# Attention and feed-forward part of a layer as one program, with the mask written into the scores' bank by VectorE

**Profile.** How to read it: one execution, slowest core, us unless ns; L and a number is a source line. 1 busy time by engine, 2 the same in 40 slices (tenths; PEclk the granted TensorE clock), 3 DMA queues, 4 the chain that set the end, 5 groups by cost and what they waited for, 6 DMA issues and landing times. The chain is left out here.

```text
span 1707.8 us, 37777 instructions
## 1 busy us (share of the span) xinstructions
PE 1627.3 (95%) x14847; PEld 897.0 (53%) x14911; DVE 1373.0 (80%) x2103; ACT 1257.8 (74%) x2154; POOL 1135.7 (66%) x941
## 2 busy tenths in 40 slices
PE   8979999999999999999999999999999998499998
PEld 7935555555555555555555555555555553266665
DVE  4658888888888888888888888888888886389997
ACT  2258888888888888888888888888888886422221
POOL 0148777877787777778777877787777777133332
PEclk9999999999999999999999999999999999699999
DMA  7100010001000001000100001000000000512221
GB/s 262 38 32 26 14 32 2 26 14 32 2 26 14 32 2 29 18 26 2 38 28 6 14 26 32 2 13 27 1 2 2 2 2 2 160 63 81 81 75 50
DMA packets 23771, 56.83 MB, mean 33 GB/s; under 512 B 6968, under 2 KB 7480, under 8 KB 22320
## 3 DMA queue, kind: packets, MB, share of 16 engines
q1 hardware_dynamic: 23600, 54.44, 9.8%
HBM read 45.50 MB, written 8.93 MB: 32 GB/s over the span
## 5 line engine op out<-in xcount | busy, mean ns | idle before, releaser
L551 PE MATMUL banks<-hT,w_q 128*128 128x512 f16 x2048 | 548.5, 380 | 8.7 <-ACT banks L921 3.7
L632 PE MATMUL banks<-o_hl,w_o 128*128 128x512 f16 x2048 | 548.4, 382 | 8.4 <-DVE o_hl L762 6.2
L921 ACT ACTIVATE banks<-banks,ratios 128x512 f32<-128x512 f32 x768 | 503.7, 664 | 64.6 <-PE banks L551 55.9
L931 ACT ACTIVATE banks<-banks,ratios 128x512 f32<-128x512 f32 x768 | 482.2, 660 | 59.6 <-PE banks L632 56.6
L835 POOL TENSOR_TENSOR q_f<-q_f,q_sin 128x1024 f32<-128x1024 f32 x128 | 301.5, 2355 | 93.9 <-DVE q_sin L717 93.9
L632 PEld LDWEIGHTS banks<-o_hl,w_o 128*128 128x128 f16 x2048 | 179.0, 98 | 279.8 <-issue 56.9
L717 DVE TENSOR_TENSOR q_sin<-banks,rope_q 64x1024 f32<-64x1024 f32 x256 | 312.8, 1222 | 8.2 <-POOL q_f L835 2.5
L551 PEld LDWEIGHTS banks<-hT,w_q 128*128 128x128 f16 x2048 | 188.6, 98 | 239.8 <-ACT banks L921 39.1
L708 DVE TENSOR_SCALAR banks<-banks,ratios 128x512 f32<-128x512 f32 x192 | 145.0, 755 | 95.8 <-PE banks L566 95.7
L578 PE MATMUL banks<-w_v,hT 128*128 128x128 f16 x3072 | 193.9, 220 | 0.0
L578 PEld LDWEIGHTS banks<-w_v,hT 128*128 128x128 f16 x3072 | 178.1, 98 | 21.7 <-issue 0.2
(11 more groups left out here) (125 smaller groups left out, 1933.5 us busy)
## 6 DMA issues: line engine op xcount, KB each, us to landing
codes<-in_codes SPq DMA_DIRECT2D x40, 512.0 KB, 3.7
accT<-in_xT SPq DMA_DIRECT2D x8, 1024.0 KB, 13.7
x_f<-in_x SPq DMA_DIRECT2D x32, 256.0 KB, 2.9
out<-res SPq DMA_DIRECT2D x32, 256.0 KB, 2.0
v_s<-in_v_scales SPq DMA_DIRECT2D x8, 256.0 KB, 4.5
hT<-aggb_rows SPq DMA_DIRECT2D x1, 2048.0 KB, 14.2
hT<-in_base_T SPq DMA_DIRECT2D x1, 1024.0 KB, 6.4
aggw_rows<-agg_sb SPq DMA_DIRECT2D x1, 512.0 KB, 2.7
```

The costliest lines, as they stand in the source:

```text
L551: mm = pe.matmul(banks[:, tile], w.q[:, n[2], kt * RF * HD + tile * HD:kt * RF * HD + (tile + 1) * HD], hT[:, kt, hp, t0:t0 + CHUNK], star ...
L632: mm = pe.matmul(o_bank(tile), w.o[:, p[2], h * D + tile * P:h * D + (tile + 1) * P], o_hl[:, op, h], start=h == 0 and op == 0, stop=op == ...
L921: act.activation(banks[:, tile], banks[:, tile], ACT.Copy, scale=w.ratios[:, n[0], tile, kt:kt + 1]).then_inc(q_scaled[tile], 1)
L931: act.activation(o_bank(tile), o_bank(tile), ACT.Copy, scale=w.ratios[:, p[0], RF + tile, h:h + 1]).then_inc(o_scaled[tile], 1)
```

**Old kernel.**

- median time of 3 runs: 1705.14 us (1704.52 to 1706.52)
- time of the profiled execution: 1709.64 us
- span of the profiled execution: 1707.8 us
- TensorE busy (matmul): 1627.3 us, 95%
- VectorE busy: 1373.0 us, 80%
- ScalarE busy: 1257.8 us, 74%
- GpSimd busy: 1135.7 us, 66%
- mean granted TensorE clock: 0.987 of full speed

**Task.**

```
def reference(x, cond_128, fside_S_0, ...):
    # conv: grouped 1-d convolution over the features, plus a context of cond_128 and a bias
    x = x + attention(conv(x, cond_128, ...), q_codes, q_scales, ...)   # 8 key heads, 32 query heads of 128,
                                                                        # RoPE, causal mask, softmax, output projection
    # cond2: per block a 32x32 matrix and a bias, mixed from 8 by a softmax over an MLP of cond_128
    y = cond2(x, cond_128, ...)                                         # einsum('boi,bih->boh', agg_w, x) + agg_b
    # ffn: base product, and the 2 best of 28 LoRA experts (rank 8) by a gate, their weights a softmax
    x = x + base(y) + lora(y)
```

**Patch.** The attention and the feed-forward program become one. After 64 rounds of the body the remaining rounds are written out by hand, with the feed-forward operations of the first four tiles set between the output projections of the last two steps; the other 28 tiles follow in the old order within a tile. The feed-forward products are unchanged in shape; the gate product, the mixed tile and the transposed LoRA values have one PSUM bank each now, where the first two had two. The weights of the feed-forward part are split into f16 halves during the convolution (new operations on ScalarE and VectorE there), stored to device memory, and loaded during the last key head into chunks of hT, which is now laid out by chunks, as each is read for the last time. The scale tables are made over ten rounds of the convolution instead of in one. From the second step on, VectorE copies the mask into the scores' bank (`write_mask`) in place of the matmul, and takes the four low halves of the values in another order. Loops of the third program that ran as hardware loops are unrolled.

```diff
+        def agg_lows(m):
+            dve.wait_ge(agg_hi, 1)
+            cols = slice(512 * m, 512 * (m + 1))
+            dve.scalar_tensor_tensor(out=agg_hl[:, 1, cols], in0=agg_sb[:, cols], scalar=FSCALE, in1=agg_hl[:, 0, cols],
+                                     op0=ALU.mult, op1=ALU.subtract).then_inc(agg_low, 1)
+
+        def f_lows(m):
+            _, _, parts, cols = f_pieces[m]
+            hi, lo = (f_hl[parts, m % 2, part, 0:cols] for part in range(2))
+            dve.wait_ge(f_hi, m + 1)
+            dve.scalar_tensor_tensor(out=lo, in0=f_src[parts, m % 2, 0:cols], scalar=FSCALE, in1=hi, op0=ALU.mult,
+                                     op1=ALU.subtract).then_inc(f_low, 1)
...
+            if n in (10, 11):
+                agg_lows(n - 10)
+            if 12 <= n < 18 + NKV // 2:
+                tables(n - 12)
+            if 23 <= n < 23 + len(f_pieces):
+                f_lows(n - 23)
...
+            if t == 6:
+                act.wait_ge(agg_done, 2)
+                act.activation(agg_hl[:, 0], agg_sb[:, 0:S * S], ACT.Copy, scale=FSCALE).then_inc(agg_hi, 1)
+            if 19 <= t < 19 + len(f_pieces):
+                m = t - 19
+                _, _, parts, cols = f_pieces[m]
+                act.wait_ge(f_loaded[m % 2], 16 * (m // 2 + 1))
+                if m >= 2:
+                    act.wait_ge(f_stored[m % 2], 16 * (m // 2))
+                act.activation(f_hl[parts, m % 2, 0, 0:cols], f_src[parts, m % 2, 0:cols], ACT.Copy, scale=FSCALE).then_inc(f_hi, 1)
...
+    part = [hT[:, ch].rearrange("p k a t -> p (k a t)") for ch in range(CHUNKS)]
+    base = part[0].rearrange("p (h k n) -> p h k n", h=2, k=KT)
+    gl = part[1][:, 0:2 * KT * GL].rearrange("p (h k n) -> p h k n", h=2, k=KT)
+    lb = part[1][0:EH, 2 * KT * GL:2 * KT * GL + 4 * D].rearrange("p (h m n) -> p h m n", h=2, m=2)
+    mixw = hT[:, 2:4].rearrange("p c k a t -> p (c k a t)").rearrange("p (h t o) -> p h t o", h=2, o=P)
+    aggb = hT[:, 4:6].rearrange("p c k a t -> p (c k a t)").bitcast(F32)
+    x_f = hT[:, 6:8].rearrange("p c k a t -> p (c k a t)").bitcast(F32).rearrange("p (t d) -> p t d", d=D)
...
-        sp.wait_ge(mixw_zeroed, 1)
-        for b in range(TB):
-            sp.dma_start(mixw_f[b * S:(b + 1) * S, :, b * S:(b + 1) * S],
-                         aggw_rows.rearrange("(t b) (i o) -> b i t o", b=TB, i=S)[b]).then_inc(ffn_loaded, 16)
-        for dst, src in ((base_f, a["base_T"]), (gl_f, a["gl_T"]), (lb_f, a["lb_T"]),
-                         (aggb, aggb_rows.rearrange("b s -> (b s)").partition_broadcast(P))):
-            sp.dma_start(dst, src).then_inc(ffn_loaded, 16)
-        sp.wait_ge(ffn_loaded, 16 * (TB + 4))
+
+        def wait_chunk(ch):
+
+            for tile in range(RF):
+                sp.wait_ge(q_psum[tile], KT * (STEPS - CHUNKS + ch + 1))
+            sp.wait_ge(k_psum, KT * (STEPS - CHUNKS + ch + 1))
+            sp.wait_ge(v_psum, STEPS - CHUNKS + ch + 1)
+
+        x_rows = a["x"].rearrange("(t p) l -> t p l", p=P)
+        out_rows = out.rearrange("(t p) l -> t p l", p=P)
+
+        def load_x(t):
+            sp.dma_start(tile_of(t), x_rows[t]).then_inc(x_loaded[t % XTILES], 16)
+
+        def store(t):
+            sp.wait_ge(res_done, t + 1)
+            sp.dma_start(out_rows[t], res[:, t % 2]).then_inc(out_stored[t % 2], 16)
+
+        sp.dma_start(iota[:], a["iota"].partition_broadcast(P)).then_inc(iota_loaded, 16)
+        wait_chunk(0)
+        sp.dma_start(base, rows.base).then_inc(base_loaded, 16)
+        wait_chunk(1)
+        sp.dma_start(gl, rows.gl).then_inc(gl_loaded, 16)
+        sp.dma_start(lb, rows.lb).then_inc(lb_loaded, 16)
+        sp.wait_ge(mixw_zeroed, 2)
+        for h in range(2):
+            for b in range(TB):
+                sp.dma_start(mixw[b * S:(b + 1) * S, h, :, b * S:(b + 1) * S],
+                             rows.aggw[:, h].rearrange("(t b) (i o) -> b i t o", b=TB, i=S)[b]).then_inc(mixw_loaded, 16)
+        wait_chunk(5)
+        sp.dma_start(aggb, rows.aggb.rearrange("b s -> (b s)").partition_broadcast(P)).then_inc(aggb_loaded, 16)
...
                 pe.wait_ge(sc_read, at(i))
-
-                pe.wait_ge(out_ready[2], at(i))
-            pe.matmul(s_bank, w.ident_b[:], w.mask_b[:].rearrange("p n s -> p (n s)"), start=True, stop=False,
-                      skip_group_check=True)
+                pe.wait_ge(mask_written, at(i))
+            if at(i) == 0:
+                pe.matmul(s_bank, w.ident_b[:], w.mask_b[:].rearrange("p n s -> p (n s)"), start=True, stop=False,
+                          skip_group_check=True)
...
+        values(PRIOR, range(TB))
+        project_v(LAST, 0)
+        project_v(LAST, 1)
+        transpose_acc(0)
+        output(PRIOR, 0, 0)
+        output(PRIOR, 1, 0)
+        transpose_acc(1)
+        output(PRIOR, 0, 1)
+        output(PRIOR, 1, 1)
+        scores(LAST)
+        output(PRIOR, 0, 2)
+        output(PRIOR, 1, 2)
+        transpose_acc(2)
+        output(PRIOR, 0, 3)
+        mix(0)
+        output(PRIOR, 1, 3)
+        output(PRIOR, 2, 0)
+        output(PRIOR, 3, 0)
+        output(PRIOR, 2, 1)
+        gate_lora(0)
+        output(PRIOR, 3, 1)
+        output(PRIOR, 2, 2)
+        mix(1)
+        output(PRIOR, 3, 2)
+        transpose_acc(3)
+        output(PRIOR, 2, 3)
+        base_out(0)
+        output(PRIOR, 3, 3)
+        lora_transpose(0)
+        gate_lora(1)
+        values(LAST, (0, 1))
+        mix(2)
+        transpose_acc(4)
+        lora_out(0)
+        values(LAST, (2, 3))
...
+        for t in range(4, TILES):
+            gate_lora(t)
+            if t + 1 < TILES:
+                mix(t + 1)
+            if t + 3 < TILES:
+                transpose_acc(t + 3)
+            lora_out(t - 1)
+            base_out(t)
+            lora_transpose(t)
+        lora_out(TILES - 1)
...
+        def write_mask(i):
+
+
+            if at(i):
+                dve.wait_ge(sc_read, at(i))
+
+                dve.wait_ge(out_ready[2], at(i))
...
         def body(n, i, p):
             if i:
                 turn_cos(i, 1)
                 turn_sin(i, 1)
             if p:
+                out_low(p, 3)
                 out_low(p, 2)
-                out_low(p, 3)
+                out_low(p, 1)
                 out_low(p, 0)
-                out_low(p, 1)
             if n:
                 scale_k(n, 0)
+            if i:
+                write_mask(i)
+            if n:
                 scale_k(n, 1)
             if i:
                 scores_T(i)
...
+        turn_cos(LAST, 1)
+        turn_sin(LAST, 1)
+        out_low(PRIOR, 3)
+        out_low(PRIOR, 2)
+        out_low(PRIOR, 1)
+        out_low(PRIOR, 0)
+        write_mask(LAST)
+        add_x(0)
+        add_x(1)
+        scores_T(LAST)
+        softmax_max(LAST)
+        add_x(2)
+        add_out(PRIOR, 0)
+        add_bias(0)
+        add_out(PRIOR, 1)
+        softmax_sum(LAST)
+        softmax_inverse(LAST)
+        softmax_T(LAST)
+        gate_first(0)
+        add_bias(1)
+        gate_second(0)
+        add_out(PRIOR, 2)
+        add_x(3)
+        add_out(PRIOR, 3)
+        lora_low(0)
+        gate_first(1)
+        out_low(LAST, 0)
+        out_low(LAST, 1)
+        add_bias(2)
+        gate_second(1)
+        out_low(LAST, 2)
+        out_low(LAST, 3)
+        add_x(4)
+        finish(0)
...
+        for t in range(4, TILES):
+            gate_first(t)
+            if t + 1 < TILES:
+                add_bias(t + 1)
+            gate_second(t)
+            if t + 3 < TILES:
+                add_x(t + 3)
+            finish(t - 1)
+            lora_low(t)
+        finish(TILES - 1)
...
+            if g == NKV - 1:
+                if ch in (3, 4):
+                    for tile in range(RF):
+                        pool.wait_ge(q_psum[tile], KT * at(i))
+                    pool.wait_ge(k_psum, KT * at(i))
+                    pool.wait_ge(v_psum, at(i))
+                    pool.memset(part[ch - 1].bitcast(F32), 0.0).then_inc(mixw_zeroed, 1)
+                return
```

More of the change, by code:

```diff
@@ L57, in layer @@
         accT = ctx.enter_context(nc.sbuf_tensor("accT", [P, NT, TOKENS], F32))
-        hT = ctx.enter_context(nc.sbuf_tensor("hT", [P, KT, 2, TOKENS], F16))
-        w_ctx = ExitStack()
-        w = HeadWeights(nc, w_ctx)
+        hT = ctx.enter_context(nc.sbuf_tensor("hT", [P, CHUNKS, KT, 2, CHUNK], F16))
+        w = HeadWeights(nc, ctx)
         with ExitStack() as c1:
[L62 to L67, removed]
+            prepare_and_convolve(nc, c1, a, bank, accT, hT, w, rows)
+        attention_and_ffn(nc, ctx, a, banks, accT, hT, w, rows, out)
 class HeadWeights:
@@ L143, in make_rope, with prepare_and_convolve @@
         return ins
[L146 to L159, removed]
+def prepare_and_convolve(nc, c, a, bank, accT, hT, w, rows):
     def sb(name, shape, dt=F32):
@@ L170, in sem, with sems @@
         return c.enter_context(nc.semaphore(name))
+    def sems(name, n):
+        return [sem(f"{name}{m}") for m in range(n)]
```

(241 more changed lines are left out.)

504 lines of the change are left out of this document (201 added, 303 removed).

**Outcome.** The edit saved 2.8% of the run time.

The changed kernel takes 1657.28 us (median of 4 runs, 1656.8 to 1658.53), the kernel before 1704.96 us beside it: a ratio of 0.972, 95% interval 0.9703 to 0.9737. That is 47.7 us less; 1658 us was predicted.

What follows compares the result with a forecast made beforehand. TensorE was taken to set the pace in the attention steps, with about 36 us lost between attention and feed-forward. Gains of 14 + 34 - 1 = 47 us took 1705 to 1658 us, range 1640 to 1678 us.

Steps and rivals of the forecast that it cites:

- The mask: Attention steps: 63 of 64 matmuls opening the scores' bank go, 0.229 us each, about 14 us on TensorE's path.
- VectorE's copy: Attention steps: a copy of 512 columns, at most about 0.77 us, fits VectorE's 3.4 us idle per step.
- The junction: Attention's end to feed-forward start: about 36 us lost to drain, clearing, loads, splits and low clock; 34 us won.
- The tiles behind it: Feed-forward part: the remaining 28 tiles keep their 6.51 us each.
- The convolution: Convolution part: it gets the splitting of the weights and may lose about 1 us.
- The slower case: Copy whole on scores' path, 49 us against 14; interleaved order stalls, 15 us of junction won: 1725 us; slower: chance 0.04.

**Why the prediction was right.**

The forecast was 1658 us, from 14 us for the mask and 34 us for the place where attention gives way to the feed-forward part (the junction), less 1 us in the convolution; the kernel takes 1657.28 us. The main cause of the gain is that junction: from the 63rd reading of the scores to the fifth tile the profiled execution went from 103.6 to 67.8 us, 35.8 us of the 47.7 us by which the medians differ. The mechanism was right there and for the mask. That the sum came out within 1 us was luck: two terms that the forecast had too small or left out cancelled.

- **The mask.** The forecast priced 63 matmuls of 512 columns at 0.229 us each, as the feed-forward part issues them, and took them to lie on the path because TensorE was busy for 491.67 of 500 us. That held. With the matmul put back in the changed kernel the 62 steps took 12.1 us longer (1669.32 against 1657.28 us in all); with the copy done alone in the kernel before they took 13.0 us less (1692.79 against 1705.69 us in all). The steps of the changed kernel are 14.0 us shorter in sum; the 1 to 2 us beyond the mask come from the other edits in the steps, and no run here tells which.
- **VectorE's copy.** The forecast let it fit into 3.4 us of idle time per step, and it did: 0.68 us of copy lie in the wait for the second product of the keys, which is 1.34 us with the matmul and 0.75 us with the copy. VectorE's busy time in a stretch of 500 us rose from 418.27 to 435.60 us, and it cost little: a step gained 0.20 to 0.21 us of the 0.229 us priced.
- **The junction.** The forecast read 36 us lost there, from TensorE's idle time and its low granted clock between 1440 and 1500 us, and counted 34 of them won; up to the fifth tile it is 35.8 us. (Its windows give 24.7 us of work at full clock, so 35 us lost.) With the weights split and loaded early but all tiles after the attention the kernel took 1676.57 us: 17.1 us of the 35.8 come with the weights in place (and x loaded earlier, in one program), and 18.7 us from filling the drain with tiles. I had expected, before that run, 16 and 24 us.
- **The tiles behind it.** The forecast said that the remaining tiles keep their 6.51 us, from the distance of two neighbouring ones. In the kernel before every second tile took 6.84 us, with a mean of 6.67 us; in the changed kernel all take 6.51 us. From the fifth tile to the end this is 4.4 us that the forecast put at nothing. It is there in every kernel here with the merged program, also with all tiles after the attention, and in none with the three programs. The traces point to the hardware loops of ScalarE and GpSimd, unrolled by the change; no run unrolls them alone.
- **The clock in the junction.** In the kernel before the granted clock was 0.83, 0.71 and 0.69 of full speed in three windows of 20 us in which TensorE was busy for 13.90, 8.43 and 10.36 us. With all tiles after the attention it was 0.86 from 1417 to 1477 us, and with the tiles between the projections 0.97. Twelve products that take 1.46 us at the full 2.4 GHz took 2.70 us after the gaps, at a granted clock of 0.50, which is 1.2 GHz. So some of what filling the gaps brings is the clock; its share was not separated. The Trainium skill, "TensorE: Matmul & The Clock Gate" (Part 1, the HAM clock gate), says that the throttled state is the default and that activity releases it; these rows agree.
- **The convolution.** This is the other term that was mis-sized: 1 us was allowed for splitting the weights there, and the splitting costs 8.6 us (1648.69 us without it). ScalarE did its instructions in the order of the program; it stood 15.1 us in six waits, the longest of 5.43 us, for late pieces of the weights, which come through a ring of two buffers, and the convolution's own copies, and TensorE behind them, stood with it. Against that the scale tables no longer hold VectorE up in one block, which ran from 42.76 to 48.23 us in the trace of before and behind which TensorE had waited 3.38 us; no run undoes this alone. Net, the stretch up to the first scores is 3.0 us longer than in the profiled execution of before. By the medians it is an estimated 14.0 + 40.2 - 47.7 = 6.5 us, if the profiled executions differ from the others in this stretch alone.
- **How they cancelled.** The junction and the pace of the tiles brought 1.8 and 4.4 us more than the 34 us, and the convolution lost about 5.5 us more than the 1 us.
- **The slower case,** the copy lying whole on the path and the hand-written order stalling, did not come: the largest gaps of TensorE in that order are about 1 us.

**What to carry to other kernels.**

Where two programs meet, count the idle time and the lowered clock of the limiting engine over the whole of drain and start, and split the gain in two: what goes away when the next stage's data are in place, and what goes away when its work fills the drain; here these were 17.1 and 18.7 us. Take the pace of a loop from several rounds: two neighbouring tiles gave 6.51 us here, and the mean was 6.67 us. Work moved to an earlier stage isn't free because its engine has idle time: an in-order engine that waits for a load in between holds back everything behind it (15.1 us of waits here), so such loads should run further ahead of their use, which no run here tried. An operation taken from the engine that sets the pace is worth its issue time there even when the engine that takes it over needs three times as long (priced at 0.23 us, 0.20 to 0.21 gained, against 0.68 us), as long as that one has a wait to put it in.

**What the runs showed of the hardware.**

Whether the matmuls of the scores, which carry no start flag, add to the mask that VectorE wrote depended here on the start flags of the matmuls that had used the bank before. With the copy alone, and the start flag on each of the four quarters in the products of values that used the bank before, the scores of the next step dropped a part of the copied mask; with the flag on the first quarter alone they took it up, and nothing else differed between the two kernels (1692.79 and 1690.49 us, against 1705.69 and 1708.29 us for the kernel before beside each). The Trainium skill, "PSUM — Partial Sum Buffer" (section on the matmul accumulator), says that such a flag clears the marks of what TensorE has written in the whole bank, whichever bytes the matmul writes, on the groups of 32 partitions that it writes, and that writes of VectorE neither set nor clear them; the two runs agree. By that rule it is the three quarters flagged before the last that lose the mask, which no run here shows by itself. The changed kernel has the flag on the first quarter alone, which the excerpt of its diff doesn't show; this change of one condition is thus a part of moving the mask to VectorE, and not a matter of time.

A subtraction of a single column on VectorE takes 0.16 us in the last two tiles of either kernel, in which GpSimd is not at work beside it. In 29 of the 32 tiles of each kernel it ended within 0.03 us of the end of GpSimd's subtraction of 512 columns (starts and lengths of the timeline), and so took 0.40 to 0.91 us according to how late GpSimd had started. So a late start of an engine with much idle time, GpSimd, lengthened the chain that TensorE waits for.
